# Score pairs in groups of three, two, three, whole projection chunks between them, and SyncE's transfers in another order

### Which function is being tuned?

```python
# each of the last three layers, x is (8, 512, 256)
h = layernorm(x)
q, k, v = heads(h @ Wq + bq), heads(h @ Wk + bk), heads(h @ Wv + bv)   # 16 heads of 16
scores = q @ k.T / 4              # causal layers: masked above the diagonal, no biases
out = softmax(scores) @ v
x = x + (0.5 if causal else 1.0) * (merge(out) @ Wo + bo)
```

### What was edited?

The steps are walked in twos by TensorE. In a double step the order was twice (unit, row, misc half, unit, row, turns, values); it is now unit, row, unit, whole misc chunk, turns, row, unit, row, values, unit, row, values. Counted across the seams, score pairs stand in groups of three, two and three. ScalarE takes both units of a step first and then the chunk; it writes proj and hi both from PSUM, where hi was copied from proj. VectorE's combining of the causal row maxima moves into a function of its own, by max_at; its statistics of a batch come two steps earlier, as do GpSimd's steps of the normalization, and the turning of x one step earlier. SyncE issues the shift rows ahead of the stacks of the same step, and the stacks 2 and 3 at steps -15 and -11 instead of both at -16.

```diff
--- before.py
+++ after.py
...
-            STEPS_ALL = range(-29, STEPS * NB + 26)
+            STEPS_ALL = range(-32, STEPS * NB + 26)
+            DOUBLE_STEPS = range(-32, STEPS * NB + 26, 2)
 
             ring_place = {}
-            for step in STEPS_ALL:
-                keys = []
-                for n in range(2):
-                    if unit_at(step)[0] is not None:
-                        keys.append(("unit", step, n))
-                    if row_at(step, n)[0] is not None:
-                        keys.append(("row", step, n))
+
+            def place(*key):
+                ring_place[key] = len(ring_place)
+
+            def place_unit(step, n):
+                if unit_at(step)[0] is not None:
+                    place("unit", step, n)
+
+            def place_row(step, n):
+                if row_at(step, n)[0] is not None:
+                    place("row", step, n)
+
+            for step in DOUBLE_STEPS:
+                place_unit(step, 0)
+                place_row(step, 0)
+                place_unit(step, 1)
                 if max_at(step)[0] is not None:
-                    keys.append(("max",) + max_at(step))
-                if batch_at(step, -25) is not None:
-                    keys.append(("turn_x", batch_at(step, -25)))
-                for key in keys:
-                    ring_place[key] = len(ring_place)
+                    place("max", *max_at(step))
+                if batch_at(step, -26) is not None:
+                    place("turn_x", batch_at(step, -26))
+                place_row(step, 1)
+                place_unit(step + 1, 0)
+                place_row(step + 1, 0)
+                place_unit(step + 1, 1)
+                place_row(step + 1, 1)
...
-                        for e, at in ((0, -22), (1, -20), (2, -16), (3, -16)):
-                            b = batch_at(step, at)
-                            if b is not None:
-
-                                if e % 2 == 0 and b >= 2:
-                                    sp.wait_ge(unit_psum, 2 * STEPS * (b - 2) + 16 * (e // 2 + 1))
-                                stack(b, e)
                         b, g = max_at(step - 1)
                         if b is not None:
 
...
                                     sp.dma_start(qst[at:at + 1, b % 2, 2 * g:2 * g + 2, :].bitcast(F32),
                                                  shift[par * 8:(par + 1) * 8, g, w, :].bitcast(F32))\
                                       .then_inc(shifted[g], 16)
+                        for e, at in ((0, -22), (1, -20), (2, -15), (3, -11)):
+                            b = batch_at(step, at)
+                            if b is not None:
+
+                                if e % 2 == 0 and b >= 2:
+                                    sp.wait_ge(unit_psum, 2 * STEPS * (b - 2) + 16 * (e // 2 + 1))
+                                stack(b, e)
...
                         unit(step, 0)
-                        b, half, part = value_at(step)
-                        if b is not None and part == 1:
-
-                            act.wait_ge(v_psum, 2 * b + half + 1)
-                            act.activation(v_aug[:, 2 * half:2 * half + 2, :, 0:HD],
+                        unit(step, 1)
+                        b, pair = value_at(step)
+                        if b is not None:
+
+                            act.wait_ge(v_psum, 2 * b + pair + 1)
+                            act.activation(v_aug[:, 2 * pair:2 * pair + 2, :, 0:HD],
                                            pb[:, 7, :].rearrange("p (s h d) -> p s h d", s=2, h=H),
                                            ACT.Copy).then_inc(v_ready, 1)
-                        b, e, part = project_at(step)
-                        if b is not None and part == 1:
+                        b, e = project_at(step)
+                        if b is not None:
 
                             act.wait_ge(p_psum, 2 * KC * b + e + 1)
+                            if b > 0:
+                                act.wait_ge(stacked[e // 2], 192 * b)
                             if 2 * KC * b + e >= 2:
                                 act.wait_ge(lo_ready, 2 * KC * b + e - 1)
                             if causal(b):
-                                act.activation(proj[:, e % 2, :], pb[:, 7, :], ACT.Copy).then_inc(proj_ready, 1)
+                                act.activation(proj[:, e % 2, :], pb[:, 7, :], ACT.Copy)
+                                act.activation(hi[:, e, :], pb[:, 7, :], ACT.Copy).then_inc(hi_ready, 1)
                             else:
-                                act.activation(proj[:, e % 2, :], pb[:, 7, :], ACT.Identity,
-                                               bias=bias_qk[:, e % 2, e // 2:e // 2 + 1]).then_inc(proj_ready, 1)
-                        unit(step, 1)
-                        b, e, part = project_at(step)
-                        if b is not None and part == 1:
-
-                            act.wait_ge(proj_ready, 2 * KC * b + e + 1)
-                            if b > 0:
-                                act.wait_ge(stacked[e // 2], 192 * b)
-                            act.activation(hi[:, e, :], proj[:, e % 2, :], ACT.Copy).then_inc(hi_ready, 1)
+                                bias = bias_qk[:, e % 2, e // 2:e // 2 + 1]
+                                act.activation(proj[:, e % 2, :], pb[:, 7, :], ACT.Identity, bias=bias)
+                                act.activation(hi[:, e, :], pb[:, 7, :], ACT.Identity, bias=bias).then_inc(hi_ready, 1)
...
                     def misc(step):
...
-                        b, e, k = project_at(step)
-                        if b is not None:
-
-                            if k == 0 and e == 0:
+                        b, e = project_at(step)
+                        if b is not None:
+
+                            if e == 0:
                                 pe.wait_ge(xnT_ready, b + 1)
                                 if b >= 3:
                                     pe.wait_ge(x_added, 2 * (b - 2))
                                 elif b == 2:
                                     pe.wait_ge(v_ready, 2)
                                 elif b == 1:
-                                    pe.wait_ge(proj_ready, 2 * KC)
-                            if k == 0 and e > 0:
-                                pe.wait_ge(proj_ready, 2 * KC * b + e)
+                                    pe.wait_ge(hi_ready, 2 * KC)
+                            else:
+                                pe.wait_ge(hi_ready, 2 * KC * b + e)
                             c, is_k = divmod(e, 2)
                             w = wcau if causal(b) else wfull
-                            last = pe.matmul(pb[:, 7, :], w[:, k, is_k, c * P:(c + 1) * P], xnT2[:, b % 2, k, :],
-                                             start=(k == 0), stop=(k == KC - 1))
-                            if k == KC - 1:
-                                last.then_inc(p_psum, 1)
+                            for k in range(KC):
+                                last = pe.matmul(pb[:, 7, :], w[:, k, is_k, c * P:(c + 1) * P], xnT2[:, b % 2, k, :],
+                                                 start=(k == 0), stop=(k == KC - 1))
+                            last.then_inc(p_psum, 1)
...
-                    for step in STEPS_ALL:
+                    for step in DOUBLE_STEPS:
                         unit(step, 0)
                         row(step, 0)
+                        unit(step, 1)
                         misc(step)
-                        unit(step, 1)
+                        turns(step)
                         row(step, 1)
-                        turns(step)
+                        unit(step + 1, 0)
+                        row(step + 1, 0)
                         values(step)
+                        unit(step + 1, 1)
+                        row(step + 1, 1)
+                        values(step + 1)
...
-                        if causal(b) and r % 8 == 7:
-
-                            if b > 0:
-                                dve.wait_ge(max_psum, NG * (b - 1) + g + 1)
-                            dve.drain()
-                            for j2 in range(2):
-                                dve.tensor_copy(row_max[:, g, :, 4 * j2], block_max[:, g, :, 4 * j2])
-                                at = slice(4 * j2 + 1, 4 * j2 + 4)
-                                last = dve.tensor_tensor(row_max[:, g, :, at], before_max[:, g, :, at],
-                                                         block_max[:, g, :, at], ALU.max)
-                            last.then_inc(max_ready, 1)
+
+                    def rows_done(step):
+
+                        b, g = max_at(step + 1)
+                        if b is None or not causal(b):
+                            return
+                        if b > 0:
+                            dve.wait_ge(max_psum, NG * (b - 1) + g + 1)
+                        dve.drain()
+                        for j2 in range(2):
```

(95 more changed lines are left out.)

1 line of the change is left out of this document (removed).

### What does the profiler show before the change?

One profiled execution on the slowest core, in us unless ns is written; L12 is line 12 of the kernel. 1 busy time (PEld: TensorE's weight loads), 2 busy tenths in 40 slices (PEclk: granted clock), 3 DMA queues, 4 the chain that ended last, 5 costly groups with the idle time before them and its releaser, 6 DMA issues.

```text
span 2129.0 us, 31389 instructions
## 1 busy us (share of the span) xinstructions
PE 1712.1 (80%) x9258; PEld 811.3 (38%) x9261; DVE 1431.9 (67%) x4235; ACT 919.5 (43%) x1452; POOL 825.9 (39%) x1225
## 2 busy tenths in 40 slices
PE   3338339985482379999999999999999999999987
PEld 1136215552361134443444333333333344444433
DVE  6763346757533267777777888888888777776774
ACT  2102012212120135555555576766767655554544
POOL 3637621212476424444444422222222344444433
PEclk9569669997696568989998999999999988888979
DMA  8214300002243364444443434433344444443420
GB/s 294 92 56 144 94 23 0 0 0 79 71 139 90 55 82 62 62 61 62 61 62 48 57 52 59 61 52 54 51 59 61 61 62 71 71 67 54 70 35 22
DMA packets 101708, 141.33 MB, mean 66 GB/s; under 512 B 21291, under 2 KB 58936, under 8 KB 100544
## 3 DMA queue, kind: packets, MB, share of 16 engines
q1 hardware_dynamic: 88992, 119.34, 32.8%
q0 software_dynamic: 9216, 16.82, 2.9%
q10 hardware_dynamic: 3360, 3.48, 0.5%
HBM read 41.49 MB, written 29.36 MB: 33 GB/s over the span
## 4 chain that ended last, share of the span: by engine, by line
PE 40%; SPq 7%; DVE 5%; issue 4%; DMA 4%; ACT 4%; POOL 1%; DVEq 1%; POOLq 0%
PE pb L1390 9%; PE pb L1278 9%; PE pb L1345 8%; PE pb L1326 6%; SPq L1154 5%; PE pb L1294 5%; DMA qst<-shift 4%; ACT probs L1198 3%; SPq L1173 2%; PE pb L1311 1%; DVE pb L1428 1%; PE pb L1368 1%; DVE x_sb L1472 1%; PE pb L1359 1%; DVE o_t L1462 1%
## 5 line engine op out<-in xcount | busy, mean ns | idle before, releaser
L1198 ACT ACTIVATE probs<-pb 128x1024 f32<-128x1024 f32 (+3 forms) x768 | 619.3, 809 | 469.2 <-PE pb L1278 467.9
L1088 POOL TENSOR_SCALAR_AFFINE_SELECT probs<-probs 128x256 f32<-128x256 f32 x512 | 208.0, 407 | 493.4 <-ACT probs L1198 484.1
L1424 DVE TENSOR_REDUCE before_max<-pb 128x2 f32<-128x256 f32 (+2 forms) x384 | 262.1, 682 | 203.3 <-PE pb L1294 203.1
L1278 PE MATMUL pb<-qst,kst 50*128 50x512 f32 (+3 forms) x1536 | 354.9, 460 | 47.5 <-DMA qst<-shift 40.1
L1421 DVE TENSOR_REDUCE row_max<-pb 128x2 f32<-128x1024 f32 x256 | 310.7, 1216 | 79.3 <-PE pb L1294 76.7
L1390 PE MATMUL pb<-probs,v_aug 128*32 128x512 f32 (+3 forms) x3072 | 348.8, 528 | 1.0 <-DVE turned L1450 0.5
L1278 PEld LDWEIGHTS pb<-qst,kst 50*128 50x128 f32 x1536 | 150.8, 194 | 519.0 <-issue 330.1
L1428 DVE CUSTOM_DVE_ANT_0 pb<-pb,mask_ts 128x128 f32<-128x128 f32 x1024 | 273.0, 308 | 38.5 <-PE pb L1294 37.8
L1294 PE MATMUL pb<-kst,qst 48*128 48x512 f32 (+3 forms) x1536 | 289.6, 375 | 7.7 <-ACT probs L1198 3.1
L1115 POOL TENSOR_TENSOR lo<-proj,hi 128x512 fp32r<-128x512 f32 x96 | 121.9, 1270 | 146.7 <-ACT hi L1228 139.9
L1294 PEld LDWEIGHTS pb<-kst,qst 48*128 48x128 f32 x1536 | 157.0, 202 | 30.7 <-ACT probs L1198 21.2
(11 more groups left out here) (189 smaller groups left out, 2146.3 us busy)
## 6 DMA issues: line engine op xcount, KB each, us to landing
qst<-hi SPq DMA_DIRECT2D x192, 128.0 KB, 4.2
kst<-hi SPq DMA_DIRECT2D x192, 128.0 KB, 5.8
slots_dram<-work SPq DMA_DIRECT2D x128, 128.0 KB, 1.8
qst<-lo SPq DMA_DIRECT2D x96, 128.0 KB, 5.1
kst<-lo SPq DMA_DIRECT2D x96, 128.0 KB, 6.4
xn_dram<-work SPq DMA_DIRECT2D x16, 512.0 KB, 3.2
arena<-in_ffn_masks SPq DMA_DIRECT2D x8, 1024.0 KB, 7.3
qst<-shift SPq DMA_DIRECT2D x384, 4.0 KB
```

The lines of the kernel that those rows point to most:

```text
L1088: pool.affine_select(out=diagonal, in_=diagonal, compare_op=ALU.is_ge, fill=0.0, base=0, pattern=[[0, 2], [1, P]], channel_multiplier=-1). ...
L1198: act.activation(probs[:, u % TPB, 2 * n:2 * n + 2, 0:width], pb[:, bank:bank + 2, 0:width], ACT.Exp, scale=HD ** -0.5).then_inc(unit_exp, 1)
L1278: last = pe.matmul(pb[:, bank + par, 0:T - q0], kst[rows, b % 2, 2 * g + n, s * P:(s + 1) * P], qst[rows, b % 2, 2 * g + n, q0:T], start=T ...
L1424: dve.tensor_reduce(before_max[:, g, :, r % 8], pb[:, bank:bank + 2, 0:t * P], AX_X, ALU.max)
```

### What were the times without the change?

| | us |
|---|---|
| time, median of 3 runs | 2124.21 (2118.54 to 2147.93) |
| the profiled execution, its own time | 2130.71 |
| its span in the profile | 2129.0 |
| TensorE busy | 1712.1 (80%) |
| VectorE busy | 1431.9 (67%) |
| ScalarE busy | 919.5 (43%) |
| GpSimd busy | 825.9 (39%) |
| mean granted TensorE clock | 0.872 |

### What happened to the run time?

New time over old: 1.0292, so slower.

| | before | after |
|---|---|---|
| time, median | 2131.84 us (4 runs, 2118.54 to 2147.93) | 2194.9 us (4 runs, 2187.35 to 2202.29) |
| ratio | | 1.0292, 95% interval 1.0204 to 1.0381 |
| span of the profiled execution | 2129.0 us | 2190.0 us |
| TensorE busy | 1712.1 us | 1682.4 us |
| mean granted TensorE clock | 0.872 | 0.885 |

The account below looks back on a forecast made before the run. The prediction took TensorE as the limit in the full layer (197.72 of 200 us busy). From 2124 us it took 38 and 20 (shift rows), 38 (chunks) and 15 (x_sb waits), added 30 (banks): 2043 us, range 1996 to 2098.

Parts of the forecast that it names:

- the allowance of 30 us for three score banks under three pairs in a row: Attention: row maxima of 1.2 us must free a bank each, so other VectorE work stalls TensorE more often; +30 us, guessed.
- The sum: Whole kernel: 2124 - 38 - 20 - 38 - 15 + 30 = 2043 us.
- 20 at the lower clock: TensorE behind the shift-row stalls: work at a lower clock that the new SyncE order would save, 20 us.
- The strongest way to the other side: Double steps: VectorE and ScalarE serve bursts late, 0.7 us each of 192, 134 us; clock drops, near 2150 us; slower 0.08.
- The chunk's saving: TensorE's projection: a whole chunk saves 0.2 us once in two steps, 24 batches x 8 x 0.2 = 38 us.
- SyncE's part: Shift rows first, stacks in two lots: nearly all of 40 us of TensorE waits go (38), plus 20 at lower clock.

### Why was the prediction wrong?

The main cause: the new order of TensorE's work makes it wait for double banks of scores. A unit is a pair of score matmuls whose double bank ScalarE's exponential reads, a row pair one whose double bank VectorE's maxima read. From one profile to the other the waits for such banks went from 2 to 105 us for banks that VectorE was reading, and from 0 to 59 us for banks that ScalarE had yet to copy. That is 162 us more. Against it stand 35 us less waiting for the shift rows, 20 for the residual add, about 16 for turns and exponentials, and 30 us less busy time: 162 - 101 = 61, and the span grew by 61 us (2129.0 to 2190.0). The clock is not what makes the changed kernel slower than the one before: its mean rose, from 0.872 to 0.885. But two changes are in this comparison. With SyncE's new order in both, TensorE's new order costs 129 us (2066.3 to 2194.9): there TensorE's busy time is 21 us longer (1661.6 to 1682.4) and the clock of the stretch from 900 to 1100 us lower (0.99 to 0.95).

**Why the banks come late.** There are three double banks for eight score pairs and a turn, so a pair takes the bank of three pairs earlier. Leaving the turns aside, in the old order (unit, row, half chunk, unit, row, values) every row pair has two other pairs, a half chunk and a values piece between it and the pair that takes its bank. In the new order (unit, row, unit, chunk, row, unit, row, values, unit, row, values) the four row pairs of a double step have between them and that pair: two pairs and the chunk; two pairs and one values piece; two pairs and two values pieces; two pairs and one values piece. By this count the second and the fourth look short, but only the fourth is. Sorting the 105.5 us by the unit that waits, 87.0 stand at the unit right ahead of the chunk, which takes the bank of the fourth row pair, and 13.8 at the unit before it; the second row pair is the first behind the chunk, and the unit that takes its bank hardly waits. In a causal layer that fourth row pair, at 988.99, had values, a unit and a row behind it (starts 989.32, 989.68, 990.05), the next unit was ready for its bank at 990.38 and got it at 990.95, when VectorE had worked off the row before and this one.

So VectorE falls behind between two chunks and runs dry while a chunk goes through TensorE. In the full layer's stretch from 1300 to 1500 us it stood idle for more than 1 us before a row pair 17 times, and never in the kernel before; from 900 to 1100 us 26 times against 13. Putting two row pairs ahead of the chunk (and the shift copies early) moved the waits and didn't end them: those for VectorE fell only from 113 to 78 us, 54 of them again at the last unit ahead of the chunk. Groups of three with half chunks, or groups of two with whole chunks, were not run, so how much the groups and how much the whole chunks cost stays open.

**The step that failed** is the allowance of 30 us for three score banks under three pairs in a row, which I called a guess. The waits for these banks measured 105 us from VectorE alone and 59 from ScalarE, 164 in all. With 164 in its place the forecast of 2043 us becomes 2177, of 2194.9 measured. The sum had also taken 58 us off TensorE's work (38 by whole chunks, 20 at the lower clock), and its busy time fell by 30. The allowance spoke of VectorE's work alone; ScalarE's copies were left out of it: that the shift copies stand behind proj and hi, 0.7 us each in the full layer, while their bank is the third one of the next group, could be read in the code ahead of time. With that one block moved ahead of the chunk the changed kernel took 2116.5 us, 78 us less. The strongest way to the other side that the prediction named (bursts served late in most double steps, 134 us, a time near 2150 us) was the true one in kind and still too small by 45 us; any slower outcome was given 8 chances in 100.

**The chunk's saving was right at full clock.** I took 0.2 us for each whole chunk. In the full layer the median chunk of four such matmuls starts 1.91 us before a row pair behind it and 1.82 us before a turn (as from 1444.15 to 1445.98), against 2 x 1.06 us for two half chunks. In the causal layers 34 of 119 whole chunks took over 2.2 us by the same measure, at a lower clock; with ScalarE's shift copies moved ahead it was 13. What the chunks gave was lost to the waits and to these.

**SyncE's part was right in kind.** I forecast 58 us, 38 of waits for the shift rows and 20 of work at the lower clock behind them. With that part alone the kernel took 2066.3 us, 71 us less than before (ratio 0.9664, 0.959 to 0.9738): 35 us of waits and 50 us of busy time went, about 21 came back as other waits. But in the sum I added it to the other half as if the two were independent. With TensorE's new order, SyncE's old and new order took 2191.4 and 2194.9 us, and the old one cost 12.6 us of waits for the shift rows there, not 40. That the pipeline already stood for the banks would explain it; it is not shown.

**What showed the banks.** With row maxima over half the columns (part of the computation left out) the changed kernel fell by 151 us and the kernel before by 36, and the waits for VectorE's banks in the changed one from 105.5 us to 23.9. About 8 us of each lie before the attention. So VectorE's time for a bank cost little in the old order and much in the new one, with VectorE busy only 64% of the span.

The Trainium skill describes the pattern in "TensorE: Matmul & The Clock Gate", section "A second HAM failure mode: psum-queue depth-cycling": in a bf16 kernel, short idle times of TensorE between groups of matmuls, while it cycled through PSUM banks, made its clock go up and down, and the cost of that was paid between bursts. The traces here agree in the causal layers: a whole chunk took 3.60 us at a granted clock of 0.53 behind a wait of 0.57 us, against 1.98 us at full clock, and taking waits away gave back busy time as well (33 us with ScalarE's copies moved, 63 us with the shorter maxima). They don't agree in the full layer of the changed kernel, where the waits came too and the clock stayed at 1.00.

### What carries over to other kernels?

Before merging pieces of work that stood between users of a small ring of buffers, write down for every buffer what lies between its filling and its next filling, and set the reader's time, with what it has queued up by then, against that. One long piece covers the reader in one place alone: here VectorE ran dry during the chunk and fell behind in the stretch without one. Look for every reader of the ring, also the rare one (here a 0.4 us copy that stood behind 1.4 us of other copies in program order). Measure the halves of a change apart before adding their gains, and keep the half that gains by itself, here SyncE's order at 2066 us.

### What did the runs show of the hardware?

In two pairs of runs TensorE gained busy time beside the waits that were taken away. With ScalarE's shift copies moved ahead, 46 us of waits of at most 1.1 us went (some 15 came back as others) and 33 us of busy time with them, for the same matmuls; the granted clock of the causal stretch from 1700 to 1900 us rose from 0.91 to 0.98. With SyncE's new order alone, 35 us of waits for the shift rows of up to 6.3 us went (about 21 came back as others) and 50 us of busy time; the clock of the stretch from 900 to 1100 us rose from 0.92 to 0.99. It doesn't hold for the sum of waits in general: from the kernel before to the changed one TensorE stood idle 91 us more and was busy 30 us less. There waits of up to 6.3 us gave way to many of at most 1.3 us.
